# Query and key weights on two queues, and the work of the small groups shared out anew

### Which function is being tuned?

```python
pos = _positions(x)                       # 128 x 128 tokens -> positions, at most 129 values
h = jnp.take(table, pos, axis=0)          # 256 wide
lin = (_layernorm(h) @ in_proj_weight.T + in_proj_bias).reshape(S, B * 16, 3, 16)
q, k, v = lin[:, :, 0], lin[:, :, 1], lin[:, :, 2]
attn = softmax(einsum('sbd,tbd->bst', q, k) * 16 ** -0.5)
h = h + einsum('bst,tbd->sbd', attn, v).reshape(S, B, 256) @ out_proj_weight.T + out_proj_bias
z = _layernorm(h)
scores = softmax(z @ router_w)            # 8 experts, the best 6 are kept
h = h + sum(weight[e] * ((silu(z @ w_gate[e]) * (z @ w_up[e])) @ w_down[e]) for e in top6) \
      + (silu(z @ ws_gate) * (z @ ws_up)) @ ws_down
```

### What does the change do?

The two halves of the query and key weights are split by the contracted index and loaded on two queues (SyncE's and ScalarE's). The keys get a place of their own (`AT_KEYS`), four more warm-up matmuls are issued, the last query, last key and late counts move to other places of the small groups (the late counts from group 9 on to bank 0), the one-hot tile of group 14 goes to GpSimd, two copies of the turned exponentials go to ScalarE, and the products of small group 1 are shared 4 to 4. Behind the small groups, `specials` and the first low part move, and the first row fetches are issued in group 12 instead of 14.

```diff
@@ -134,8 +134,8 @@
...
 BATCHES = [x for x in batches() if x[0] >= G1]
-HOT_POOL = [NG - 1]
-HOT_AFTER = {0: (7, 8), 1: (9,), 2: (10,), 3: (11, 12), 4: (13,), 5: (14,)}
+HOT_POOL = [NG - 1, NG - 2]
+HOT_AFTER = {0: (7, 8), 1: (9,), 2: (10,), 3: (11,), 4: (12,), 5: (13,)}
 COUNT_AFTER = {2: (7, 8), 3: (9, 10), 4: (11, 12), 5: (13,), 6: (14, 15)}
@@ -157,6 +157,8 @@
...
 assert AT_IOTA + P <= AT_O
+AT_KEYS = HOT_AT[NG - 1] + GB * P // 2
+assert AT_KEYS + QUADS * (NPOS + 1) <= AT_GU1
 
@@ -228,7 +230,6 @@
...
         qT = part(region, 3328, QUADS, NPOS + 1)
-        kT = part(region, 3848, QUADS, NPOS + 1)
         w_v_sb = part(region, 4368, K, D)
@@ -256,6 +257,7 @@
...
         flat = ctxT[:, :, :].rearrange("p k r -> p (k r)")
+        kT = part(flat, AT_KEYS, QUADS, NPOS + 1)
         hot_small = flat[:, 0:NE * HW // 2].bitcast(BF16).rearrange("p (b q) -> p b q", b=NE)
@@ -423,12 +425,10 @@
...
             sp.dma_start(t2[:, 0, :], table[0:P, :]).then_inc(ld_table, 16)
-            sp.dma_start(x_sb, x).then_inc(ld_x, 16)
             sp.wait_ge(row_zero, 1)
             sp.dma_start(t2[0:1, 1, :], table[P:P + 1, :]).then_inc(ld_table, 16)
-            for i in range(2):
-                sp.dma_start(w_qk_sb[:, :, :, D * i:D * (i + 1)],
-                             w_qk.rearrange("p k (j n) -> p k j n", j=2)[:, :, :, D * i:D * (i + 1)]).then_inc(ld_w[i], 16)
+            sp.dma_start(x_sb, x).then_inc(ld_x, 16)
+            sp.dma_start(w_qk_sb[:, 0], w_qk.rearrange("p k (j n) -> p k j n", j=2)[:, 0]).then_inc(ld_w[0], 16)
             sp.dma_start(w_v_sb, w_v).then_inc(ld_wv, 16)
@@ -489,7 +489,7 @@
...
             pe.wait_ge(ones_set, 1)
-            fill(18, bank[3])
+            fill(22, bank[3])
             pe.wait_ge(ld_keep, 16)
@@ -502,9 +502,9 @@
...
             def queries_keys(g):
-                pe.wait_ge(ld_w[g // 2], 16)
                 for j in range(2):
                     for k in range(K):
+                        pe.wait_ge(ld_w[k], 16)
                         last = mm(bank[(6, 7, 4, 5)[g]][:, j * N1:(j + 1) * N1], w_qk_sb[:, k, j, g * P:(g + 1) * P], xnT[:, k, :],
@@ -543,18 +543,20 @@
...
             scores(1)
-            for i in range(3, G1 - 1):
+            for i in range(3, G1):
                 early_counts(i)
-            pe.wait_ge(qd_ready, 1)
-            for g in range(QUADS):
-                last = mm(bank[0][0:H, HW:HW + NPOS], Qd[:, g, :], kT[:, g, 0:NPOS], start=(g == 0), stop=(g == QUADS - 1))
-            last.then_inc(q129_ps, 1)
-            early_counts(G1 - 1)
 
...
                 last.then_inc(v_ps, 1)
+
+            def last_query():
+                nc.tensor.transpose(bank[0][0:H, D:D + P], Es[:, :, P], ident)
+                pe.wait_ge(qd_ready, 1)
+                for g in range(QUADS):
+                    last = mm(bank[0][0:H, HW:HW + NPOS], Qd[:, g, :], kT[:, g, 0:NPOS], start=(g == 0), stop=(g == QUADS - 1))
+                last.then_inc(q129_ps, 1)
 
@@ -564,9 +566,9 @@
...
             def last_key():
+                pe.wait_ge(count_sb, 1)
                 pe.wait_ge(q129_exp, 1)
-                nc.tensor.transpose(bank[0][0:H, 0:P], Es[:, :, P], ident).then_inc(etk_ps, 1)
-                nc.tensor.transpose(bank[0][:, P:P + H], E129[:, 0:P], ident[0:H, 0:H]).then_inc(etk_ps, 1)
+                nc.tensor.transpose(bank[1][:, P:P + H], E129[:, 0:P], ident[0:H, 0:H]).then_inc(etk_ps, 1)
 
@@ -574,10 +576,11 @@
...
                 w = hot_width(i)
+                o = bank[1] if i <= G1 + 1 else bank[0]
                 for b in range(GB * i, GB * (i + 1)):
-                    last = mm(bank[1][0:w, b:b + 1], onehot(i)[:, b - GB * i, :], ones_bf, start=True, stop=True)
+                    last = mm(o[0:w, b:b + 1], onehot(i)[:, b - GB * i, :], ones_bf, start=True, stop=True)
                 if i == NG - 1:
-                    last = mm(bank[1][0:H, 256:257], is129.to_broadcast([P, H]), ones_bf, start=True, stop=True)
+                    last = mm(o[0:H, 256:257], is129.to_broadcast([P, H]), ones_bf, start=True, stop=True)
                 if i in (G1 + 1, NG - 1):
@@ -601,8 +604,8 @@
...
 
-            pe.wait_ge(et_dve, 4)
-            pe.wait_ge(et_act, 2)
+            pe.wait_ge(et_dve, 2)
+            pe.wait_ge(et_act, 4)
             pe.wait_ge(count2_sb, 1)
@@ -642,20 +645,23 @@
...
                     values()
-                if g == 1:
-                    last_value()
-                if g == 2:
-                    last_key()
-                    pe.wait_ge(vb_sb, 1)
-                    mm(bank[1][:, NE:NB], zero_bf.to_broadcast([P, P]), zero_bf.to_broadcast([P, NB - NE]), start=True, stop=True)
+                    last_query()
                 if g == G1 - 1:
...
                         step()
+                if g == 1:
+                    last_value()
+                if g == 2:
+                    pe.wait_ge(vb_sb, 1)
+                    mm(bank[1][:, NE:NM], zero_bf.to_broadcast([P, P]), zero_bf.to_broadcast([P, NM - NE]), start=True, stop=True)
                 if g == 3:
-                    pe.wait_ge(count_sb, 1)
+                    pe.wait_ge(q129_exp, 1)
+                    mm(bank[0][:, NM:NB], zero_bf.to_broadcast([P, P]), zero_bf.to_broadcast([P, NB - NM]), start=True, stop=True)
+                if g == 5:
+                    last_key()
                 if g < G1 - 1:
@@ -884,6 +890,7 @@
...
             A = nc.scalar.activation
+            act.dma_start(w_qk_sb[:, 1], w_qk.rearrange("p k (j n) -> p k j n", j=2)[:, 1]).then_inc(ld_w[1], 16)
             act.dma_start(cst, consts[:, C_COL:C_ALL]).then_inc(ld_cst, 16)
@@ -917,24 +924,33 @@
...
 
+            act.wait_ge(et_ps, 2)
+            A(ET[:, 4:8, :].rearrange("p h q -> p (h q)"), bank[3][:, :], ACT.Copy).then_inc(et_act, 1)
+            ET_last = ET[:, 8:16, :].rearrange("p (j h) q -> p j h q", j=2)
+            act.wait_ge(et_ps, 3)
+            A(ET_last[:, :, 0:2, :], bank[4].rearrange("p (j h q) -> p j h q", j=2, h=2), ACT.Copy).then_inc(et_act, 1)
             for i in range(2):
...
 
-            def cv_small_part(g):
+            def cv_small_part(g, lo=0, hi=6):
                 after(act, us_ps, 4 * (g - 1))
-                for i in range(6):
+                for i in range(lo, hi):
                     last = A(cv_small[:, g % 2, i, :], v_small, ACT.Copy, scale=count[:, GB * g + i:GB * g + i + 1])
-                last.then_inc(cvs_act, 1)
-
+                return last
+
+            def cv_small_whole(g):
+                cv_small_part(g).then_inc(cvs_act, 1)
+
+            act.wait_ge(count2_sb, 1)
+            act.wait_ge(v_small_sb, 2)
+            act.wait_ge(qd_ready, 1)
+            cv_small_part(1, 0, 2)
             act.wait_ge(den1_ps, 4)
...
                 A(den_small[:, 4 * r:4 * r + 4, :].rearrange("p h b -> p (h b)"), bank[6 + r][:, 0:4 * NE], ACT.Copy).then_inc(den1_sb, 1)
-            act.wait_ge(count2_sb, 1)
-            act.wait_ge(v_small_sb, 2)
-            act.wait_ge(q129_ps, 1)
-            cv_small_part(1)
+            cv_small_part(1, 2, 4).then_inc(cvs_act, 1)
 
@@ -957,14 +973,11 @@
...
                 if g + 2 < G1:
-                    cv_small_part(g + 2)
+                    cv_small_whole(g + 2)
                 if g == 1:
                     act.wait_ge(q129_max, 1)
+                    A(ETk, bank[0][0:H, D:D + P], ACT.Copy).then_inc(etk_sb, 1)
                     A(E129, bank[0][0:H, HW:HW + NPOS], ACT.Exp, bias=qmax).then_inc(q129_exp, 1)
-                if g == 2:
-                    act.wait_ge(etk_ps, 2)
-                    A(ETk, bank[0][0:H, 0:P], ACT.Copy).then_inc(etk_sb, 1)
-                    A(ET129[:, :], bank[0][:, P:P + H], ACT.Copy).then_inc(etk_sb, 1)
                 if g == G1 - 2:
@@ -1010,6 +1023,8 @@
...
 
+            act.wait_ge(etk_ps, 1)
+            A(ET129[:, :], bank[1][:, P:P + H], ACT.Copy).then_inc(etk_sb, 1)
             cv_part(G1 + 1, 0, 5)
@@ -1139,13 +1154,11 @@
...
                 score_maxima(i)
-            early_hots(5)
+            for i in range(5, G1):
+                early_hots(i)
             dve.wait_ge(qk_sb, 8)
...
             for i in range(4, 6):
-                score_maxima(i)
-            early_hots(6)
-            for i in range(6, 8):
                 score_maxima(i)
@@ -1154,23 +1167,19 @@
...
                                 b_v_sb[rows, :].rearrange("p (s q d) -> p s q d", s=2, q=2)[:, :, r, :], ALU.add).then_inc(v_small_sb, 1)
+            score_maxima(6)
             dve.wait_ge(count2_ps, 2)
             V.tensor_copy(count[:, 0:NE], bank[0][:, 0:NE]).then_inc(count2_sb, 1)
-            for i in range(2):
-                dve.wait_ge(et_ps, i + 1)
-                V.tensor_copy(ET[:, 4 * i:4 * i + 4, :].rearrange("p h q -> p (h q)"), bank[2 + i][:, :]).then_inc(et_dve, 1)
+            score_maxima(7)
+            dve.wait_ge(et_ps, 1)
```

(58 more changed lines are left out.)

### What did one profiled run look like?

The page is one execution under the profiler, slowest core; times in us unless marked ns, Lnnn a source line. Parts: engine busy times, 40 slices in busy tenths (PEclk is TensorE's granted clock), DMA queues, the critical chain, the costliest instruction groups (busy, mean ns, idle before and its releaser), DMA issues.

```text
span 895.0 us, 17991 instructions
## 1 busy us (share of the span) xinstructions
PE 879.0 (98%) x6374; PEld 850.6 (95%) x6374; DVE 702.2 (78%) x1729; ACT 325.6 (36%) x727; POOL 535.8 (60%) x576
## 2 busy tenths in 40 slices
PE   8799999999999999999999999999999999999998
PEld 6699899999999999999999999999999999999998
DVE  5878677887887878878878778788788787787875
ACT  3668533333333333332332332333333333323322
POOL 6447454666666656666566566666665665666643
PEclk9999999999999999999999999999999999999999
DMA  8900010222122221221221212212212212122112
GB/s 296 360 31 1 21 34 19 47 86 73 53 83 59 65 85 39 80 82 44 84 71 54 83 46 80 84 42 83 78 48 83 69 56 83 43 82 78 48 67 71
DMA packets 33421, 66.96 MB, mean 75 GB/s; under 512 B 4722, under 2 KB 23796, under 8 KB 32948
## 3 DMA queue, kind: packets, MB, share of 16 engines
q1 hardware_dynamic: 23300, 39.77, 11.9%
q0 software_dynamic: 9312, 25.44, 10.6%
q10 hardware_dynamic: 720, 0.59, 0.3%
HBM read 31.96 MB, written 33.82 MB: 73 GB/s over the span
## 4 chain that ended last, share of the span: by engine, by line
PE 91%; DVE 2%; issue 0%; ACT 0%; DVEq 0%
PE psum L693 28%; PE psum L694 27%; PE psum L695 27%; PE psum L812 3%; PE psum L680 2%; PE psum L725 2%; PE psum L735 1%; PE psum L737 1%; DVE region L1348 1%; PE psum L795 0%; DVE region L1371 0%; PE psum L816 0%; DVE region L1387 0%; DVE region L1345 0%; DVE region L1350 0%
## 5 line engine op out<-in xcount | busy, mean ns | idle before, releaser
L1548 POOL TENSOR_TENSOR hid_lo<-region,hid_hi 128x384 fp32r<-128x384 f32 x220 | 223.9, 1018 | 242.3 <-ACT hid_hi L1052 241.6
L693 PE MATMUL psum<-xT_hi,wgu_hi 128*128 128x384 f32 x880 | 295.8, 336 | 0.0
L694 PE MATMUL psum<-xT_lo,wgu_hi 128*128 128x384 f32 x880 | 295.4, 336 | 0.0
L695 PE MATMUL psum<-xT_hi,wgu_lo 128*128 128x384 f32 x880 | 295.3, 336 | 0.0
L1052 ACT ACTIVATE hid_hi<-region 128x384 fp32r<-128x384 f32 x220 | 115.7, 526 | 408.7 <-DVE region L1371 408.7
L693 PE MATMUL psum<-wdn_hi,hid_hi 128*128 128x256 f32 x660 | 192.5, 292 | 1.7 <-DVE region L1387 1.0
L695 PE MATMUL psum<-wdn_hi,hid_lo 128*128 128x256 f32 x660 | 185.8, 282 | 0.0
L694 PE MATMUL psum<-wdn_lo,hid_hi 128*128 128x256 f32 x660 | 185.6, 281 | 0.0
L693 PEld LDWEIGHTS psum<-xT_hi,wgu_hi 128*128 128x128 f32 x880 | 165.7, 188 | 0.3 <-ACT ctxT L1010 0.3
L694 PEld LDWEIGHTS psum<-xT_lo,wgu_hi 128*128 128x128 f32 x880 | 165.7, 188 | 0.0
L695 PEld LDWEIGHTS psum<-xT_hi,wgu_lo 128*128 128x128 f32 x880 | 165.2, 188 | 0.0
(11 more groups left out here) (192 smaller groups left out, 1025.2 us busy)
## 6 DMA issues: line engine op xcount, KB each, us to landing
out<-region SPq DMA_DIRECT2D x20, 768.0 KB, 3.3
compact_rows<-keep SPq DMA_DIRECT2D x1, 8448.0 KB, 25.6
compact_rows<-region SPq DMA_DIRECT2D x21, 256.0 KB, 2.2
ctxT<-in_w_ffn SPq DMA_DIRECT2D x3, 1280.0 KB, 11.6
compact_rows<-region SPq DMA_DIRECT2D x21, 128.0 KB, 1.7
region<-compact_rows,out_idx POOLq DMA_INDIRECT x125, 3.3
region<-biased_rows,table_idx POOLq DMA_INDIRECT x66, 2.7
region<-in_w_qk SPq DMA_DIRECT2D x2, 512.0 KB, 8.4
```

Source lines behind the costliest of these rows:

```text
L693: mm(o, lhs[0], rhs[0], start=start, stop=False)
L694: mm(o, lhs[0], rhs[1], start=False, stop=False)
L695: return mm(o, lhs[1], rhs[0], start=False, stop=stop)
L1548: G.tensor_tensor(hid_lo[:, slot, :], hid[:, j % 2, :], hid_hi[:, slot, :].bitcast(F32), ALU.subtract).then_inc(hlo_done, 1)
```

### What were the times without the change?

| | before |
|---|---|
| median of 3 runs | 897.82 us (897.72 to 898.68) |
| profiled execution | 896.86 us |
| its span in the profile | 895.0 us |
| TensorE busy | 879.0 us, 98% |
| VectorE, GpSimd, ScalarE busy | 702.2, 535.8, 325.6 us |
| mean granted TensorE clock | 0.998 |

### Faster or slower?

The edit cost 1.1% of the run time.

| | before | after |
|---|---|---|
| median | 898.68 us (5 runs, 897.72 to 899.71) | 908.77 us (5 runs, 904.86 to 909.44) |
| profiled execution, its span | 896.86 us, 895.0 us | 909.24 us, 907.4 us |
| TensorE busy | 879.0 us | 889.0 us |
| mean granted TensorE clock of the profiled execution | 0.998 | 0.987 |

The changed kernel is slower: the ratio is 1.0107, 95% interval 1.0082 to 1.0132. Its runs lie in two clusters, 904.9 to 905.0 us with a mean granted clock of 0.991 to 0.992, and 908.8 to 909.4 us at 0.987.

The account below looks back on a forecast made before the run. TensorE was taken as the bound, busy 879.0 of 895.0 us. Gains of 6.2 less 0.9, 3.9 and 0.6 left 0.8 us, taken as 1.4 faster: 896.4 us, 8 times in 10 between 892.0 and 899.8.

Parts of the forecast that it names:

- VectorE is nearly full there, so I count 2.7 of the 3.8: Small groups: of TensorE's waits for L1200, L963, L1195 and L1129 (1.1, 1.3, 1.0, 0.4 us), 2.7 us come back.
- The clock: Behind the pause before group 13: a pause that long may lower TensorE's clock, costing perhaps 0.6 us on average.
- The fetches: Row fetches in group 12 delay GpSimd's products of group 13: cost 4.9 us, give back 0.96, net 3.9.
- The start: Query and key matmuls: weights earlier by the second queue and earlier full clock win 2.0 us, less 0.2 for warm-up.
- The two waits just ahead of and in the first small groups: Waits for L1170 and L928 (0.96 and 0.69 us) shrink by 0.8, as copies go to ScalarE and products are shared.
- The last key is copied late: ScalarE copies the last key after two column copies needing TensorE's transposes, and the sums wait for it: costs 0.9 us.
- The wait for the normalising at 58 us: Behind the small groups: specials and the first low part leave the path at 58 us, winning 0.9 us.
- the strongest way to the other side: Fetch pause costs 4.9 us and some 1.5 us of half clock, small groups give back only 1 us: 899.5 us.

### Why was the prediction wrong?

The prediction was 896.4 us, a little faster; the changed kernel took 908.77 us against 898.68 us. What it got wrong and right, step by step:

**The main cause of the outcome.** Two things in the change make it slower, and each one costs twice, once as a wait and once as a lower clock. The one-hot tiles of groups 12 and 13 were put one small group later than they are needed: TensorE waits 1.48 and 1.78 us for them and then runs at half clock from about 48.8 to 62.4 us. And the row fetches, issued by GpSimd ahead of the products of group 13, hold TensorE 4.95 us, with more half clock behind that. With the tiles alone put back a group earlier the kernel took 900.25 us; with the fetches alone put back, 902.29 us; with both, 893.81 us against 897.20 us for the kernel before in the same session (ratio 0.9975, 0.9950 to 0.9999).

**"VectorE is nearly full there, so I count 2.7 of the 3.8" in the small groups.** The prediction took four waits of TensorE there, 3.8 us in all, and expected 2.7 us of them back. This step failed. The four waits did go (3.76 us), but 4.90 us of others came, the 1.48 and 1.78 us for the late tiles and 1.64 us in the midst of the transposes of small group 0, whose cause stays open. I added up the waits that would go and looked at no new order. The change takes tile 12 from behind small group 3 to behind group 4 and tile 13 from group 4 to group 5, and leaves the counts where they were, so VectorE's tile and TensorE's counts, formerly a group apart, fall into the same one. It is to be read from two lines of the diff, `HOT_AFTER` against the unchanged `COUNT_AFTER`. Up to the products of small group 4, before this bites, the change had in fact won 2.6 us (37.97 against 40.57 us); at those of group 6 it was 1.31 us behind, 3.9 us lost in the two groups.

**The clock.** I had counted 0.6 us for it, in one place, behind the long pause. It cost some 9 us by estimate (20.5 us more at half clock, 1.6 of them idle), and mostly elsewhere. From the products of small group 6 to those of group 7 the lag behind the kernel before grows from 1.31 to 5.85 us; 3.4 us of that are one stretch of sums that took 7.07 instead of 3.69 us, and 0.7 the wait for the last key. At group 13 it is 6.71 us, without the pause there (11.56 - 4.85). That the two short waits are the cause was shown: with the fetches put back and 24 matmuls of zeros put into the waits, the counts start as late as in the changed kernel (42.10 and 46.66 us), the clock reads 1.00 from 46 us on, and the kernel took 896.72 us, instead of 902.29 us with the fetches put back alone. The Trainium skill, page "TensorE: Matmul & The Clock Gate", section "A second HAM failure mode: psum-queue depth-cycling", says that TensorE idling briefly and often between groups of matmuls can make its clock swing between the two levels. The trace agrees in part: behind waits of 1.48 and 1.78 us, with 2.8 us of work between them, the clock fell, but it fell once and stayed down for 13.7 us. And in the kernel before it stayed at 1.00 behind waits of 1.07, 1.30 and 1.01 us. Behind the long pause the clock cost 2.8 us (the first four units of group 13 took 8.20 instead of 5.39 us).

**The fetches.** The prediction said that GpSimd, issuing the row fetches ahead of its values for group 13, would hold TensorE for all of that time. The mechanism was right and its first term nearly exact: I had read 4.86 us, and TensorE stood 4.95 us. The whole was undersized: 4.9 of pause less 1.0 regained before group 15 was to be 3.9, and with 0.6 for the clock 4.5. The traces show 6.55 us: 4.85 us more idle time than before at this place, 2.8 of half clock, less 1.1 regained. The repair was worth 6.5 us by the medians (908.77 to 902.29), 5.0 us by the ratios to the kernel before.

**The start.** The prediction counted 2.0 us for the weights on a second queue and an earlier full clock, less 0.2 us for four more warm-up matmuls. This missed too: the query and key matmuls start 0.63 us later, and the first 24 take 4.60 us (4.57 before), as the clock is at half speed for 3.4 us in both. The weights came earlier: SyncE's half was issued at 1.94 us and landed 7.0 us later, at about 8.9, ScalarE's at about 5.6 us. But they stood at the head of ScalarE's queue, and the 4 KB of query and key biases behind them now landed 7.6 us after their issue instead of 4.3. ScalarE's timeline of the changed kernel (ACT is ScalarE):

```profile
10.25 0.20 ACT L901 ACTIVATE region<-region 128x4 f32<-128x4 f32 x1 [5.20 <-DMA region<-in_b_qk]
10.37 0.37 ACT L903 ACTIVATE region<-psum 128x260 f32<-128x260 f32 x1
```

Its instruction on the biases stands ahead of the copy of the normalised rows (L903), which the matmuls need, and so they started at 10.79 instead of 10.16 us; the profile shows this chain, but no run tried the biases alone. The table also landed later, although its last row was issued earlier (1.18 us instead of 1.64): VectorE's first statistics on it start at 5.14 us instead of 4.33, and the normalising of the table, which goes by way of them and of GpSimd, at 7.45 instead of 6.62 (DVE is VectorE, L1111 and L1124). No run tried whether the weights on the second queue are what delayed it.

```profile
5.14 0.75 DVE L1111 BATCH_NORM_STATS2 small<-region 128x6 f32<-128x256 f32 x2 [5.14 <-DMA region<-in_table]
...
7.45 0.73 DVE L1124 TENSOR_SCALAR region<-region,small 128x256 f32<-128x256 f32 x2
```

The Trainium skill, page "DMA: Bandwidth & Descriptors", section "Issuing engines are not separate DMA queues", says that transfers started by different engines run on the same 16 DMA engines and interleave. The trace agrees: in the window from 5 to 10 us these engines were 0.96 busy (0.87 before) and moved 340 instead of 278 GB/s, and while the weights landed earlier, the table and the biases landed later.

**What was right.** The two waits just ahead of and in the first small groups that were to shrink by 0.8 us (for L1170 and L928) shrank by 0.87. The last key is copied late and the sums wait for it, 0.67 us where 0.9 was expected. The wait for the normalising at 58 us (0.9) is gone. All are small.

**The range.** 892.0 to 899.8 us held the cases that I had thought of; the strongest way to the other side, 899.5 us, had the pause and a clock term, but no loss in the small groups. The sum of the waits on a page says what idle time a change can at most give back, and nothing of what it may add.

### What carries over to other kernels?

When work of one engine is moved by a step in a pipeline, set the table that says when it is made beside the table that says when it is used: a producer and consumer that fall into the same step serialise, even where the producer was moved only to relieve its engine. When TensorE is near its limit, price each new idle stretch by the clock as well: here 3.3 us of waits cost 8.5 us by the medians (4.3 us by the ratios), and 24 matmuls of zeros in them took back 5.6. Before putting a long instruction sequence, such as indirect fetches, on a helper engine, look for what stands behind it in that engine's order and how much slack that has; here there was none, and 4.86 us of issue became 4.95 us of idle time on TensorE.

### What did the runs show of the hardware that was not expected?

- Two idle stretches of TensorE of 1.48 and 1.78 us within 6 us were followed by some 13.7 us at half clock, though TensorE was busy for nearly all of that time. The kernel before has waits of 1.07, 1.30 and 1.01 us between 29 and 40 us, about as close (they begin 4.2 and 5.4 us apart, the other two 4.3 us), and its clock reads 1.00 from 20 to 66 us. What sets the two cases apart was not tried.
- The same program doesn't meet the lower clock alike in each execution. The changed kernel's runs have mean clocks of 0.987 or 0.991 to 0.992 and lie 4 us apart. All four variants have the same order at the start as the changed kernel: with the tiles, the fetches or both put back the first 24 query and key matmuls took 2.95 us in the profiled execution, in that of the changed kernel 4.60 us and in that with the zeros 4.53 us. With the tiles put back a group earlier, 3 of 12 executions still had a mean clock some 0.005 to 0.008 below the others'; with the zeros none of 10 had.
- Four kilobytes on a queue behind 512 and 448 KB of other loads landed 7.6 us after their issue, against 4.3 us behind the 448 KB alone. The other queue's loads were ordered anew as well, so the runs don't show how much of it is the work of the 512 KB.
